# One small fold for each gather: splitting the second halving add of a DLRM tower's feature sums on GpSimd

## The chip, the cores and the metric

The kernel runs on one core of one Trainium2 chip. The metric is the device time of one execution in microseconds. Five engines matter: PE (TensorE, matrix products and transposes), DVE (VectorE), ACT (ScalarE), POOL (GpSimd) and SP (SyncE, which here only starts transfers). Each engine runs its own instructions in order; semaphores tie them together.

## What is computed

2048 samples look up 32 embedding rows of 64 numbers, one from each of 32 tables. For each of the 496 pairs of features i < j a bilinear form with a 64x64 matrix of its own is computed, and for each feature the sum of its 64 numbers. These 528 values and 16 dense ones go through a small network.

```python
e = jnp.stack([tbl_0[ids[:, 0]], ..., tbl_31[ids[:, 31]]], axis=1)      # (2048, 32, 64)
II, JJ = np.triu_indices(32, k=1)
z = jnp.sum(e, axis=-1)
outer = jnp.einsum('bpd,pde,bpe->bp', e[:, II, :], kernels, e[:, JJ, :])
h = jnp.concatenate([z, outer, dense_ctx], axis=1)
h = jnp.maximum(h @ W_top1 + b_top1, 0.0)
h = jnp.maximum(h @ W_top2 + b_top2, 0.0)
y = h @ W_top3
```

All is float32. The change touches only the way to `z`, the sums of single features.

## The kernel before

**Tiling.** The samples go in NQ = 8 slices (q = 0 to 7) of QB = 256, each of TILES = 2 tiles of 128 samples on the partitions. The features go in STAGES = 16 stages of two. A stage is fetched by GATHERS = 4 indirect DMAs (2 tiles x 2 features), each of 128 rows of 64 numbers, so there are 8 x 16 x 4 = 512 gathers. `gathered` holds GR = 16 stages, one slice, and the stages of slice q + 1 overwrite those of slice q.

**POOL** issues the gathers (line 267) and works on what landed. IN_FLIGHT = 4 gathers are under way. Ahead of gather k it runs `halve(k - 4)` (line 242), which adds the first 32 numbers of each landed row to the last 32 into `x_half`; it counts `x_halved`. After every second one it runs `fold` (line 250), which adds 16 and 16 numbers for the two features of one tile into `x_fold`; it counts `x_folded`. DVE finishes the sums from `x_fold` (`sum_x`, line 417, one instruction for one stage in slice 0, for two stages later). Ahead of a stage's first gather POOL waits until PE has transposed that stage of the slice before (`tr_filled`), and for the stages of turned blocks until the last product that reads them is made (`prod_ready`). The order of POOL's work is written out in its loop.

**PE** transposes the gathered stages (line 501) and ACT keeps them in `x_t` (line 313). A slice then has NE = 32 even steps (lines 569 and 571: matrices as weights, samples as columns) and NT = 32 turned steps (line 585: samples as weights, four matrices as 512 columns), one behind the other in turn from slice 1 on. Each writes one of MR = 3 buffers of `m_ps`, and PE waits for `prod_ready` of the step three back before it writes a buffer again. DVE multiplies each step's result: an even one by `x_t` into `prod` (line 433), which PE then sums over the partitions (line 599); a turned one by the gathered rows themselves, straight from `gathered` (line 455), which ACT (line 361) or DVE (line 463) sums.

**What waits for POOL.** The transposes of a stage, and the turned products. Turned steps 0 to 7 of a slice read block 1 (stages 4 to 7), 8 to 15 block 2 (stages 8 to 11), 16 to 31 block 3 (stages 12 to 15). The first product of a block waits until all stages up to the block's last are halved:

```python
if t == 0:
    dve.wait_ge(x_halved, (q * STAGES + first + COLS) * GATHERS)
dve.wait_ge(step_done, p + 1)
```

So in slice 7 the first product of block 1 waits for halving add (7 x 16 + 8) x 4 = 480, that of block 2 for 496, that of block 3 for 512; in slice 1 that of block 1 waits for the 96th, in slice 6 for the 416th. DVE's queue is in order, and the even products behind that product wait with it. The products of turned steps 0, 8 and 16 are made by DVE into `turned_dve`. The small network of slice q - 1 (lines 520, 526 and 532) runs between the steps of slice q; after the last slice it runs alone.

Of the kernel before, what the change touches and what calls it, by code (L numbers as in the profile page):

```python
# [5 lines left out]
B, F, D = 2048, 32, 64  # L6
DENSE, H1, H2 = 16, 512, 256
P = 128
NQ = 8
QB = B // NQ  # L10
TILES = QB // P
STAGES = F // 2
GATHERS = 2 * TILES
GR = STAGES
XR = 2 * STAGES
IN_FLIGHT = 4
# [122 lines left out]
def dlrm_tower(nc, ids, tables, kmat, dense_t, w1, b1, w2, b2, w3, out):  # L139
    fp32, i32 = mybir.dt.float32, mybir.dt.int32  # L140
    ALU = mybir.AluOpType
# [4 lines left out]
    with ctx:  # L146
        def sb(name, shape, dt=fp32):
            return ctx.enter_context(nc.sbuf_tensor(name, shape, dt))
# [4 lines left out]
        def sem(name):  # L153
            return ctx.enter_context(nc.semaphore(name))
# [1 line left out]
        k_sb = sb("k_sb", [P, NK, P])  # L156
        x_t = sb("x_t", [P, XR, QB])
        gathered = sb("gathered", [P, TILES, GR, 2 * D])
        x_half = sb("x_half", [P, TILES, 2, D // 2])
        x_fold = sb("x_fold", [P, GR, TILES, 2, D // 4])  # L160
        prod = sb("prod", [P, PR, 2, 2 * QB])
        turned_act = sb("turned_act", [P, BA, 2, COLS * P])
# [35 lines left out]
        x_halved = sem("x_halved")  # L198
        x_folded = sem("x_folded")
# [14 lines left out]
        def place(what, q, n):  # L214

            return PLACE[what, q, n] + 1

        def place_of_stage(q, a):

            return place("x", q, a - a % STAGES_AT_ONCE[q])  # L220
# [6 lines left out]
        @block.gpsimd  # L227
        def _(pool):
            nc.gpsimd.memset(ident[:], 0.0).then_inc(zeroed, 1)
            pool.wait_ge(zeroed, 1)  # L230
            nc.gpsimd.affine_select(out=ident[:], in_=ident[:], compare_op=ALU.not_equal, fill=1.0,
                                    base=0, pattern=[[-1, P]], channel_multiplier=1).then_inc(consts_ready, 1)
            pool.wait_ge(idx_loaded, 16)

            def halve(k):
                G, n = divmod(k, GATHERS)
                t, f = divmod(n, 2)
                at = gathered[:, t, G % GR, f * D:(f + 1) * D]
                pool.wait_ge(gather_landed[k % IN_FLIGHT], (k // IN_FLIGHT + 1) * 16)
                if k >= GATHERS:  # L240
                    pool.wait_ge(x_folded, (k - GATHERS) // 2 + 1)
                nc.gpsimd.tensor_tensor(x_half[:, t, f, :], at[:, 0:D // 2], at[:, D // 2:D], ALU.add).then_inc(x_halved, 1)  # L242

            def fold(j):

                G, t = divmod(j, TILES)
                pool.wait_ge(x_halved, 2 * j + 2)
                if t == 0 and G >= GR:
                    pool.wait_ge(x_summed, G - GR + 1)
                nc.gpsimd.tensor_tensor(x_fold[:, G % GR, t, :, :], x_half[:, t, :, 0:D // 4],  # L250
                                        x_half[:, t, :, D // 4:D // 2], ALU.add).then_inc(x_folded, 1)

            for k in range(NQ * STAGES * GATHERS):
                G, n = divmod(k, GATHERS)
                q, a = divmod(G, STAGES)
                t, f = divmod(n, 2)
                if k >= IN_FLIGHT:
                    halve(k - IN_FLIGHT)
                if k > IN_FLIGHT and (k - IN_FLIGHT) % 2 == 0:
                    fold((k - IN_FLIGHT) // 2 - 1)  # L260
                if n == 0 and G >= GR:
                    pool.wait_ge(tr_filled, place_of_stage(q - 1, a))
                    pool.wait_ge(x_halved, (G - GR + 1) * GATHERS)
                    if a // COLS in LAST_TURNED[q - 1]:

                        pool.wait_ge(prod_ready, (q - 1) * NS + LAST_TURNED[q - 1][a // COLS] + 1)
                nc.gpsimd.indirect_dma_start(  # L267
                    out=gathered[:, t, G % GR, f * D:(f + 1) * D], out_offset=None, in_=tables[2 * (STAGES - 1 - a) + f],
                    in_offset=bass.IndirectOffsetOnAxis(ap=idx[:, k:k + 1], axis=0),
                ).then_inc(gather_landed[k % IN_FLIGHT], 16)  # L270
            for k in range(NQ * STAGES * GATHERS - IN_FLIGHT, NQ * STAGES * GATHERS, 2):
                fold(k // 2 - 1)
                halve(k)
                halve(k + 1)
            fold(NQ * STAGES * TILES - 1)

        @block.sync
        def _(sp):
# [124 lines left out]
        def _(dve):  # L403
# [5 lines left out]

            def sum_x(q, a, n):  # L410
                G = q * STAGES + a
                dve.wait_ge(x_folded, (G + n) * TILES)
                if q >= 2 and a == 0:

                    dve.wait_ge(tr_filled, place("xsum", q - 2, 0))
                at = G % GR
                nc.vector.tensor_reduce(z_nat[:, q % 2, :, 2 * a:2 * a + 2 * n].rearrange("p t (s f) -> p s t f", f=2),
                                        x_fold[:, at:at + n, :, :, :], axis=AX.X, op=ALU.add).then_inc(x_summed, n)
# [49 lines left out]
            for q in range(NQ):  # L468
                for s, (kind, n) in enumerate(STEPS[q]):
                    if kind == "turned":  # L470
                        if BY_VECTOR[n] and len(waiting) == BD:
                            sum_turned(*waiting.pop(0))
                        turned_product(q, n)
                        if BY_VECTOR[n]:
                            waiting.append((q, n))
                        continue
                    for what, h, a in AHEAD.get((q, n), ()):
                        if what == "x":
                            sum_x(h, a, STAGES_AT_ONCE[h])
                    product(q, n)  # L480
                    if waiting and n % GROUP == GROUP - 1:
                        sum_turned(*waiting.pop(0))
# [4 lines left out]
        def _(pe):  # L487
# [70 lines left out]
            def multiply(q, e):  # L558
                p, at = q * NS + STEP_OF[q]["even", e], K_AT["even", e]
                if q == 0:  # L560
                    pe.wait_ge(k_loaded[K_OF[at]], 16)
                for a in range(STAGES):
                    if FIRST[a] == e and (a == STAGES - 1 or FIRST[a + 1] != e):

                        pe.wait_ge(tr_kept, place_of_stage(q, a))
                if p >= MR:
                    pe.wait_ge(prod_ready, p - MR + 1)
                for n, (a0, a1, _, _) in enumerate(EVEN[e]):
                    nc.tensor.matmul(m_ps[:, p % MR, 0, n * QB:(n + 1) * QB], k_sb[0:D, at + n, :], x_t[0:D, slot(q, a0), :],  # L569
                                     start=True, stop=True)  # L570
                    last = nc.tensor.matmul(m_ps[:, p % MR, 1, n * QB:(n + 1) * QB], k_sb[D:P, at + n, :], x_t[D:P, slot(q, a1), :],  # L571
                                            start=True, stop=True)
                last.then_inc(step_done, 1)
# [127 lines left out]
```

## Time and profile before

| | |
|---|---|
| median of 3 runs | 861.17 us (860.66 to 861.3) |
| the profiled execution | 861.3 us |
| its span (first to last instruction) | 859.5 us |
| mean granted clock of TensorE over the span | 0.982 |
| DMA | 28.77 MB, mean 33 GB/s |
| busiest POOL line | 267, the gathers: 512 of 958 ns, 490.3 us |
| POOL's adds | 242: 512 of 262 ns, 134.2 us; 250: 256 of 255 ns, 65.3 us |

The profile gives busy time for each engine, the chain of work that ended last, groups of instructions with what ended the idle time before them, and a timeline. A busy share is an average over the whole span; the timeline shows in what order and how tightly the instructions stand. The time outside the span is 861.3 - 859.5 = 1.8 us.

### The profile page before, as it was taken

The page shows a single profiled execution, that of the slowest core. Times are in us where ns is not written, and L with a number is a line of the kernel's source. Part 1 is how long each engine was busy: PE and PEld are TensorE (multiplying, and loading weights), DVE is VectorE, ACT ScalarE, POOL GpSimd, SP SyncE. Part 2 cuts the span into 40 slices and gives each one's busy share as a digit, 9 for nine tenths or more (in the row PEclk, how much of TensorE's full clock was granted, in tenths as well). Part 3 has the DMA queues.
Part 4 walks back from the last instruction along what each step waited for, and adds up shares of the span by engine and source line. Part 5 has one row for each costly group of instructions (what it writes and reads, how often), then busy time and mean ns, then how long its engine had stood idle before and what let it go on. Part 6 is the DMA issues. An engine that isn't in the chain of part 4 may idle for free.

```text
span 859.5 us, 20937 instructions
## 1 busy us (share of the span) xinstructions
PE 790.3 (92%) x5904; PEld 451.8 (53%) x5904; DVE 709.9 (83%) x684; ACT 685.3 (80%) x5281; POOL 677.1 (79%) x1286
## 2 busy tenths in 40 slices
PE   0269997899999999999999999999999999999997
PEld 0134443455555555555555555555555555555545
DVE  0139997798998889898998889988998889988980
ACT  0009989688897889888898889888898789978892
POOL 7888888888888888888888888888888888880000
PEclk9969999899999999999999999999999999999998
DMA  4553111111111111111111111111111111110000
GB/s 128 168 173 106 23 23 24 23 23 23 25 25 23 24 23 24 23 26 23 23 25 23 24 23 25 23 23 24 23 24 25 23 23 23 26 23 3 2 2 0
DMA packets 19971, 28.77 MB, mean 33 GB/s; under 512 B 8968, under 2 KB 9616, under 8 KB 18960
## 3 DMA queue, kind: packets, MB, share of 16 engines
q0 software_dynamic: 16384, 16.81, 10.9%
q1 hardware_dynamic: 3472, 10.63, 3.8%
q8 instruction: 47, 0.77, 0.4%
q14 instruction: 68, 0.56, 0.2%
HBM read 27.40 MB, written 0.01 MB: 32 GB/s over the span
## 4 chain that ended last, share of the span: by engine, by line
PE 63%; POOL 15%; ACT 8%; issue 7%; DVE 5%; DMA 0%; POOLq 0%; DVEq 0%
PE m_ps L585 20%; PE m_ps L569 18%; POOL gathered L267 11%; PE acc L599 9%; PE tr L520 8%; ACT turned_act L361 7%; POOL x_half L242 3%; PE tr L526 3%; PE tr L501 3%; DVE turned_act L455 2%; DVE prod L433 1%; POOL x_fold L250 1%; PE m_ps L520 1%; PE tr L532 1%; DVE z_turned L463 1%
## 5 line engine op out<-in xcount | busy, mean ns | idle before, releaser
L361 ACT ACTIVATE turned_act<-turned_act 128x64 f32<-128x64 f32 x2560 | 612.3, 243 | 23.6 <-DVE turned_act L455 23.6
L267 POOL DMA_INDIRECT gathered<-in_tbl,idx x512 | 490.3, 958 | 86.3 <-POOL x_fold L250 38.2
L361 ACT ACTIVATION_READ_ACCUMULATOR turned_act<-turned_act 128x1 f32 x2560 | 484.4, 189 | 0.0
L433 DVE TENSOR_TENSOR prod<-m_ps,x_t 128x1024 f32<-128x1024 f32 x256 | 310.8, 1215 | 3.0 <-PE m_ps L571 3.0
L569 PE MATMUL m_ps<-x_t,k_sb 64*128 64x256 f32 x1024 | 277.2, 392 | 13.7 <-DVE turned_act L455 7.1
L571 PE MATMUL m_ps<-x_t,k_sb 64*128 64x256 f32 x1024 | 277.5, 392 | 0.0
L585 PE MATMUL m_ps<-k_sb,x_t 64*128 64x512 f32 x1024 | 276.7, 618 | 0.1
L569 PEld LDWEIGHTS m_ps<-x_t,k_sb 64*128 64x128 f32 x1024 | 185.0, 189 | 132.3 <-issue 82.7
L455 DVE TENSOR_TENSOR turned_act<-m_ps,gathered 128x1024 f32<-128x1024 f32 x160 | 194.4, 1216 | 20.8 <-PE m_ps L585 20.8
L571 PEld LDWEIGHTS m_ps<-x_t,k_sb 64*128 64x128 f32 x1024 | 184.5, 189 | 0.0
L455 DVE TENSOR_TENSOR turned_dve<-m_ps,gathered 128x1024 f32<-128x1024 f32 x96 | 117.2, 1221 | 53.9 <-PE m_ps L585 43.3
L242 POOL TENSOR_TENSOR x_half<-gathered 128x32 f32<-128x32 f32 x512 | 134.2, 262 | 11.1 <-DMA gathered<-in_tbl,idx 1.9
L599 PE MATMUL acc<-prod,sel 128*32 128x256 f32 x2048 | 137.9, 387 | 0.0
L585 PEld LDWEIGHTS m_ps<-k_sb,x_t 64*128 64x128 f32 x1024 | 88.7, 187 | 57.4 <-issue 46.9
L463 DVE TENSOR_REDUCE z_turned<-turned_dve 128x16 f32<-128x1024 f32 x96 | 116.0, 1208 | 0.0
L501 PE MATMUL tr<-ident,gathered 128*128 128x128 f32 x256 | 45.5, 296 | 46.4 <-POOL x_half L242 46.4
L599 PEld LDWEIGHTS acc<-prod,sel 128*32 128x32 f32 x2048 | 53.7, 109 | 65.4 <-issue 27.4
L501 PEld LDWEIGHTS tr<-ident,gathered 128*128 128x128 f32 x256 | 27.4, 144 | 98.9 <-POOL x_half L242 66.8
L520 PE MATMUL tr<-z_sb,w_sb 128*128 128x256 f32 x280 | 67.9, 389 | 1.1 <-ACT z_sb L335 1.0
L313 ACT ACTIVATE x_t<-tr 128x512 f32<-128x512 f32 (+1 forms) x72 | 38.1, 530 | 37.8 <-PE tr L501 37.8
L250 POOL TENSOR_TENSOR x_fold<-x_half 128x32 f32<-128x32 f32 x256 | 65.3, 255 | 0.2
L520 PEld LDWEIGHTS tr<-z_sb,w_sb 128*128 128x128 f32 x280 | 50.9, 190 | 18.9 <-issue 8.6
(33 smaller groups left out, 160.6 us busy)
## 6 DMA issues: line engine op xcount, KB each, us to landing
gathered<-in_tbl,idx POOLq DMA_INDIRECT x512
k_sb<-in_kmat SPq DMA_DIRECT2D x7, 1024.0 KB, 4.8
w_sb<-in_w SPq DMA_DIRECT2D x1, 1280.0 KB
k_sb<-in_kmat SPq DMA_DIRECT2D x2, 256.0 KB, 3.4
k_sb<-in_kmat SPq DMA_DIRECT2D x1, 512.0 KB, 5.2
w_sb<-in_w SPq DMA_DIRECT2D x1, 512.0 KB
idx<-in_ids SPq DMA_DIRECT2D x1, 256.0 KB, 2.7
z_sb<-in_dense_t SPq DMA_DIRECT2D x8, 16.0 KB
```

Source lines behind the costliest of these rows:

```text
L242: nc.gpsimd.tensor_tensor(x_half[:, t, f, :], at[:, 0:D // 2], at[:, D // 2:D], ALU.add).then_inc(x_halved, 1)
L267: nc.gpsimd.indirect_dma_start(out=gathered[:, t, G % GR, f * D:(f + 1) * D], out_offset=None, in_=tables[2 * (STAGES - 1 - a) + f], in_of ...
L361: last = nc.scalar.activation(row, row, ACT.Copy, accum_out=z_turned[:, q % 2, t, 16 * c + n:16 * c + n + 1])
L433: nc.vector.tensor_tensor(prod[:, r % PR, :, :].rearrange("p u (e n) -> p u e n", e=2), m_ps[:, p % MR, :, :].rearrange("p u (e n) -> p u ...
L455: nc.vector.tensor_tensor(to, m_ps[:, p % MR, :, :], other, ALU.mult).then_inc(prod_ready, 1)
L463: nc.vector.tensor_reduce(z_turned[:, q % 2, t, 16 * c:16 * c + 16], turned_dve[:, (q * NTD + RANK[i]) % BD, :, :].rearrange("p f (u n) -> ...
L501: last = nc.tensor.transpose(tr[:, c, t * P:(t + 1) * P], gathered[:, t, (G + c) % GR, :], ident[:])
L520: last = nc.tensor.matmul(to, w1_sb[:, b, n * P:(n + 1) * P], z_sb[:, q % 2, b, :], start=(begin and b == blocks[0]), stop=(end and b == b ...
L569: nc.tensor.matmul(m_ps[:, p % MR, 0, n * QB:(n + 1) * QB], k_sb[0:D, at + n, :], x_t[0:D, slot(q, a0), :], start=True, stop=True)
L571: last = nc.tensor.matmul(m_ps[:, p % MR, 1, n * QB:(n + 1) * QB], k_sb[D:P, at + n, :], x_t[D:P, slot(q, a1), :], start=True, stop=True)
L585: last = nc.tensor.matmul(m_ps[:, p % MR, f, :], x_t[f * D:(f + 1) * D, slot(q, m), t * P:(t + 1) * P], k_sb[f * D:(f + 1) * D, at:at + CO ...
L599: last = nc.tensor.matmul(acc[c * 32:c * 32 + 32, 0:QB], sel[:, 30 - 2 * row:62 - 2 * row], prod[:, (q * NE + e) % PR, u, n * QB:(n + 1) * ...
```

## The change

`fold` runs once for each gather instead of once for each two. It adds 16 and 16 numbers of one feature of one tile, so there are 512 folds over 128x16 in place of 256 over 128x32. `x_half` shrinks from two tiles of two features to two slots of one feature, used in turn. `x_folded` counts 4 for a stage instead of 2, and the waits on it follow.

```diff
-        x_half = sb("x_half", [P, TILES, 2, D // 2])
+        x_half = sb("x_half", [P, 2, D // 2])
...
-                if k >= GATHERS:
-                    pool.wait_ge(x_folded, (k - GATHERS) // 2 + 1)
-                nc.gpsimd.tensor_tensor(x_half[:, t, f, :], at[:, 0:D // 2], at[:, D // 2:D], ALU.add).then_inc(x_halved, 1)
-
-            def fold(j):
-
-                G, t = divmod(j, TILES)
-                pool.wait_ge(x_halved, 2 * j + 2)
-                if t == 0 and G >= GR:
+                if k > 1:
+                    pool.wait_ge(x_folded, k - 1)
+                nc.gpsimd.tensor_tensor(x_half[:, k % 2, :], at[:, 0:D // 2], at[:, D // 2:D], ALU.add).then_inc(x_halved, 1)
+
+            def fold(k):
+                G, n = divmod(k, GATHERS)
+                t, f = divmod(n, 2)
+                pool.wait_ge(x_halved, k + 1)
+                if n == 0 and G >= GR:
                     pool.wait_ge(x_summed, G - GR + 1)
-                nc.gpsimd.tensor_tensor(x_fold[:, G % GR, t, :, :], x_half[:, t, :, 0:D // 4],
-                                        x_half[:, t, :, D // 4:D // 2], ALU.add).then_inc(x_folded, 1)
+                nc.gpsimd.tensor_tensor(x_fold[:, G % GR, t, f, :], x_half[:, k % 2, 0:D // 4],
+                                        x_half[:, k % 2, D // 4:D // 2], ALU.add).then_inc(x_folded, 1)
...
-                if k > IN_FLIGHT and (k - IN_FLIGHT) % 2 == 0:
-                    fold((k - IN_FLIGHT) // 2 - 1)
+                if k > IN_FLIGHT:
+                    fold(k - IN_FLIGHT - 1)
...
-            for k in range(NQ * STAGES * GATHERS - IN_FLIGHT, NQ * STAGES * GATHERS, 2):
-                fold(k // 2 - 1)
+            for k in range(NQ * STAGES * GATHERS - IN_FLIGHT, NQ * STAGES * GATHERS):
                 halve(k)
-                halve(k + 1)
-            fold(NQ * STAGES * TILES - 1)
+                fold(k - 1)
+            fold(NQ * STAGES * GATHERS - 1)
...
-                dve.wait_ge(x_folded, (G + n) * TILES)
+                dve.wait_ge(x_folded, (G + n) * GATHERS)
```

The middle of the program on POOL's queue, two gathers before (`x_half` is written by the halving add, `x_fold` by the fold):

```order
L267 DMA gathered<-in_tbl,idx 128x64
L242 TENSOR_TENSOR x_half<-gathered 128x32
L267 DMA gathered<-in_tbl,idx 128x64
L242 TENSOR_TENSOR x_half<-gathered 128x32
L250 TENSOR_TENSOR x_fold<-x_half 128x32
```

and two gathers of the same place on POOL after the change:

```order
L267 DMA gathered<-in_tbl,idx 128x64
L242 TENSOR_TENSOR x_half<-gathered 128x32
L250 TENSOR_TENSOR x_fold<-x_half 128x16
L267 DMA gathered<-in_tbl,idx 128x64
L242 TENSOR_TENSOR x_half<-gathered 128x32
L250 TENSOR_TENSOR x_fold<-x_half 128x16
```

A fold of half the size now stands behind each halving add, where a fold stood behind every second one.

The end of POOL's queue, from its last gather (the last halving adds release DVE's products of block 3 in slice 7), before:

```order
L267 DMA gathered<-in_tbl,idx 128x64
L250 TENSOR_TENSOR x_fold<-x_half 128x32
L242 TENSOR_TENSOR x_half<-gathered 128x32
L242 TENSOR_TENSOR x_half<-gathered 128x32
L250 TENSOR_TENSOR x_fold<-x_half 128x32
L242 TENSOR_TENSOR x_half<-gathered 128x32
L242 TENSOR_TENSOR x_half<-gathered 128x32
L250 TENSOR_TENSOR x_fold<-x_half 128x32
```

and after the change:

```order
L267 DMA gathered<-in_tbl,idx 128x64
L242 TENSOR_TENSOR x_half<-gathered 128x32
L250 TENSOR_TENSOR x_fold<-x_half 128x16
L242 TENSOR_TENSOR x_half<-gathered 128x32
L250 TENSOR_TENSOR x_fold<-x_half 128x16
L242 TENSOR_TENSOR x_half<-gathered 128x32
L250 TENSOR_TENSOR x_fold<-x_half 128x16
L242 TENSOR_TENSOR x_half<-gathered 128x32
L250 TENSOR_TENSOR x_fold<-x_half 128x16 x2
```

Behind the last gather stand five small folds in place of three. The order on PE, DVE, ACT and SP is the same as before.

## Rows read from the trace of the kernel before

**Rows 1.** Busy us (share) and instructions of each engine, from the page.

```profile
PE 790.3 (92%) x5904; PEld 451.8 (53%) x5904; DVE 709.9 (83%) x684; ACT 685.3 (80%) x5281; POOL 677.1 (79%) x1286
```

**Rows 2.** Engine busy times, clock and DMA in stretches of the span.

```profile
core 0: us, PE busy (x) PEld busy (x) DVE busy (x) ACT busy (x) POOL busy (x), PEclk, DMA share, GB/s
0.00:60.00 60.00, 17.51 (x84) 10.08 (x84) 9.13 (x18) 4.35 (x9) 49.83 (x97) 0.86 0.48 148
...
650.00:748.00 98.00, 97.21 (x744) 55.94 (x742) 88.60 (x85) 85.58 (x663) 86.13 (x165) 1.00 0.13 24
```

**Rows 3.** Timeline of POOL: start us, us, engine, line, operation, [idle before <-releaser].

```profile
401.25 0.96 POOL L267 DMA_INDIRECT gathered<-in_tbl,idx  x1 [0.16 <-POOL x_fold L250]
...
402.64 0.96 POOL L267 DMA_INDIRECT gathered<-in_tbl,idx  x1 [0.16 <-issue]
403.61 0.27 POOL L242 TENSOR_TENSOR x_half<-gathered 128x32 f32<-128x32 f32 x1
403.82 0.26 POOL L250 TENSOR_TENSOR x_fold<-x_half 128x32 f32<-128x32 f32 x1
404.24 0.95 POOL L267 DMA_INDIRECT gathered<-in_tbl,idx  x1 [0.16 <-POOL x_fold L250]
...
405.64 0.95 POOL L267 DMA_INDIRECT gathered<-in_tbl,idx  x1 [0.16 <-POOL x_half L242]
```

**Rows 4.** Timeline of POOL: halving adds 96, 416, 480, 496 and 512.

```profile
152.29 0.27 POOL L242 TENSOR_TENSOR x_half<-gathered 128x32 f32<-128x32 f32 x1
...
633.71 0.27 POOL L242 TENSOR_TENSOR x_half<-gathered 128x32 f32<-128x32 f32 x1
...
729.91 0.27 POOL L242 TENSOR_TENSOR x_half<-gathered 128x32 f32<-128x32 f32 x1
...
753.90 0.26 POOL L242 TENSOR_TENSOR x_half<-gathered 128x32 f32<-128x32 f32 x1
...
774.80 0.25 POOL L242 TENSOR_TENSOR x_half<-gathered 128x32 f32<-128x32 f32 x1 [0.34 <-DMA gathered<-in_tbl,idx]
```

**Rows 5.** Timeline of DVE: products of turned blocks 1 to 3.

```profile
152.59 1.23 DVE L455 TENSOR_TENSOR turned_dve<-m_ps,gathered 128x1024 f32<-128x1024 f32 x1 [7.96 <-POOL x_half L242]
...
641.24 1.22 DVE L455 TENSOR_TENSOR turned_dve<-m_ps,gathered 128x1024 f32<-128x1024 f32 x1
...
737.84 1.22 DVE L433 TENSOR_TENSOR prod<-m_ps,x_t 128x1024 f32<-128x1024 f32 x1
738.97 1.22 DVE L455 TENSOR_TENSOR turned_dve<-m_ps,gathered 128x1024 f32<-128x1024 f32 x1
...
764.02 1.22 DVE L455 TENSOR_TENSOR turned_dve<-m_ps,gathered 128x1024 f32<-128x1024 f32 x1
...
788.99 1.21 DVE L455 TENSOR_TENSOR turned_dve<-m_ps,gathered 128x1024 f32<-128x1024 f32 x1
```

**Rows 6.** Timeline of PE (the shapes behind the operation) around DVE's products.

```profile
153.87 0.79 PE L569 MATMUL m_ps<-x_t,k_sb 64*128 64x256 f32 x1 [3.69 <-DVE turned_dve L455]
...
157.59 0.72 PE L501 MATMUL tr<-ident,gathered 128*128 128x128 f32 x4
...
742.14 0.48 PE L569 MATMUL m_ps<-x_t,k_sb 64*128 64x256 f32 x1
...
744.07 0.66 PE L501 MATMUL tr<-ident,gathered 128*128 128x128 f32 x4
...
768.41 0.38 PE L569 MATMUL m_ps<-x_t,k_sb 64*128 64x256 f32 x1
```

**Rows 7.** Timeline of POOL at the start of the span.

```profile
0.25 0.10 POOL L693 MEMSET const-float32-0.0<- 128x1 f32 x1 [0.25 <-issue]
0.28 0.10 POOL L693 MEMSET const-float32-1.0<- 128x1 f32 x1
...
0.74 0.20 POOL L229 MEMSET ident<- 128x128 f32 x1 [0.29 <-POOLq L693]
```

**Rows 8.** Stretches around the stall of slice 1; columns as in rows 2.

```profile
153.00:156.00 3.00, 2.13 (x10) 1.79 (x12) 3.00 (x4) 0.00 (x0) 2.65 (x6) 0.50 0.13 22
```
## The prediction, made before the changed kernel ran

> **What bounds the kernel now.** The page's busy shares come first [rows 1]: PE 92%, POOL 79%. Read alone they say that PE is the bound and POOL has a fifth of the span to spare. The stretches of one slice's length correct this [rows 2]: in the first 60 us PE works 17.5 us while POOL works 49.8; from then on PE works 97.2 of 98 us, and POOL still works 86. So I read POOL instruction by instruction [rows 3]. Between a gather and the next instruction there is almost nothing, and what is idle is 0.16 us ahead of each gather. Two gathers, two halving adds and one folding add fill 401.25 to 404.24, 2.99 us, without a wait for anybody. POOL is 79% busy and yet never free until its last halving add ends at 775.05 [rows 4]. The reader is to see that a share of busy time hides this.
>
> Then the race between the two. Per slice of 256 rows, PE's rhythm is read at DVE's first product of turned block 1: 641.24 in slice 6, 738.97 in slice 7, so 97.73 us [rows 5]. POOL's is read at the last halving add that this product waits for: the 416th ends at 633.98, the 480th at 730.18, so 96.2 us [rows 4]. POOL is the faster by only 1.5 us a slice. In slice 1 it is not ahead at all: the product starts at 152.59 after 7.96 us of idling for the 96th halving add, which starts at 152.29 and ends at 152.56 [rows 4, 5]. Hence the slack of that product: 0.0 us in slice 1, 7.3 in slice 6 (641.24 - 633.98), 8.8 in slice 7 (738.97 - 730.18). Block 2 in slice 7: 764.02 - 754.16 (the 496th) = 9.9 us; block 3: 788.99 - 775.05 (the 512th) = 13.9 us [rows 4, 5]. The transposes are less tight: PE's second one after that product starts at 744.07 [rows 6] on stages whose adds were ended at 730.18, 13.9 us of slack. DVE's turned products are where a slower POOL is felt first.
>
> **The change, part by part.** Gathers, halving adds, and everything on PE, DVE, ACT and SP stay. The smaller x_half frees memory and nothing else. The waits keep their distance: a fold still stands behind the halving add that follows its own input, and its input was ended one gather earlier (0.96 us), so neither wait holds. DVE's column sums wait for a whole stage's folds, and the last of those stands where the old one stood. This is costed at nothing, since only waits already met change.
>
> What is added is 256 instructions on POOL: 512 folds of 128x16 in place of 256 of 128x32. **Price of the old fold.** Gather to gather takes 1.60 us with a fold between (402.64 to 404.24), and 1.39 or 1.40 without (401.25 to 402.64, 404.24 to 405.64) [rows 3]. The old fold costs 0.205 us of POOL's time, less than the 0.26 us that its row shows, since it starts before the add ahead of it has ended.
>
> **Price of the new one.** No row shows an add over 16 elements. Upper bound: the size costs nothing, 0.205 us, since a fold and a halving add take the same 0.26 us. Lower bound: all is size, 0.10 us. Between them the memsets help [rows 7]: one element takes 0.10 us, 128 take 0.20, so 0.8 ns per element for one stream, 13 ns for 16 elements; an add moves three streams (two in, one out), 38 ns at the same rate. I take 32 ns, near the second, since an add reads twice. The new fold: 0.205 - 0.032 = 0.173 us. A pair of gathers grows by 2 x 0.173 - 0.205 = 0.141 us.
>
> The Trainium skill (GPSIMD Engine Reference, section 3.1) puts a two-input add on this engine at about 2.6 cycles an element at 1.2 GHz, because both inputs share one read port. By an estimate from this page, 16 elements are 35 ns, a pair grows by 0.135 us and the time is 883 us. The nearest row, the memset, has one stream and shows 0.8 ns; no row here shows 2.2.
>
> By the duration in its row the old fold would cost 0.26 us [rows 3], and a pair would grow by 0.26 - 0.064 = 0.196 us. I go by the spacing of the starts, as it is what the next gather sees. The Trainium skill says the same (Perfetto Trace Analysis, GPSIMD Engine Instruction): a POOL instruction's span is unreliable and is to be timed by start-to-start spacing. By the durations the sum would give 898 us.
>
> **The sum.** The 496th halving add stands behind 248 pairs, so it comes 248 x 0.141 = 35.0 us later. Of this, 9.9 us is the slack of block 2's product in slice 7. A further part is absorbed on PE. The new wait sits in DVE's queue ahead of the product at 764.02; behind it stand the even products, the column sums and z_turned, and ACT and PE wait for those. But PE has three m_ps buffers and notices only when it needs the product's own buffer back, three steps on: that step starts at 768.41 [rows 6] and the product ends at 765.24, 3.2 us to spare. At block 1 it is 742.14 against 740.19, 1.9 us. DVE runs back to back there (1.13 us from start to start, 737.84 to 738.97, and no idle time [rows 5]) and can't make up at once, so I take 1.8 us. Delay: 35.0 - 9.9 - 1.8 = 23.3 us. Block 1 gives 240 x 0.141 - 8.8 - 1.9 = 23.1, block 3 gives 256 x 0.141 - 13.9 - 1.8 = 20.4: the three nearly tie, and block 2 decides. From there to the end the work is PE's and unchanged. The profiled run took 861.3 us, its span 859.5, and the median is 861.2, so the sum is made on 861.3: 861.3 + 23.3 = **884.6 us**. POOL's cycle per slice becomes 96.2 + 32 x 0.141 = 100.7 us against PE's 97.7; PE is to idle some 3 us in each slice from the second on.
>
> **Rivals.**
> (a) The fold's size is nearly free. Both 128x32 adds taking the same time shows nothing on this, so only the memset's slope speaks against. 13 ns saved gives 0.179 us a pair, 861.3 + 44.4 - 11.7 = 894; nothing saved gives 50.8 - 11.7, 900.4.
> (b) Size costs more than the three streams say: 50 ns saved is 0.105 us a pair, 26.0 - 11.7, 875.6; beyond that down to 863.
> (c) The clock. After the stalls of slice 1, the last of 3.69 us, the granted clock was 0.50 of full speed, which is 1.2 GHz [rows 6, 8], and PE took 3.72 us (153.87 to 157.59) for the even and the turned step that take 1.93 at full clock (742.14 to 744.07). If the new idle time of slice 7 does the same, 1.8 us comes on top: 886.4. Against it: PE is to idle 3 us a slice, in slice 1 it was more.
> (d) POOL's lead hides it. PE is 92% busy and POOL has ended 84 us ahead of the span. The lead would hide it if a pair grew by less than 1.5 us / 32 = 0.048 us: the wait of slice 1 would move by 48 x 0.048 = 2.3 us at most and never come back. It asks for a new fold of 0.126 us or less, with 79 ns saved, twice what three streams give. About 862.
> (e) Faster. POOL can overlap small instructions: the three memsets of one element start 0.03 us apart though each lasts 0.10 [rows 7]. If the small folds ran in the shadow of the adds ahead like this, 0.03 us each, a pair would take 2 x (1.395 + 0.03) = 2.85 us instead of 2.99, and the product of slice 1 would be released 48 x 0.14 = 6.7 us earlier out of its wait of 7.96: about 855. It decides where a new fold costs less than 0.10 us. Against it: the old fold overlaps the add ahead by 0.05 us only, and the gather behind it still starts 0.16 us after its end.
>
> **How the numbers follow.** Forecast, 20 to 50 ns saved by the halved size: 0.57, from 875.6 to 891. (a) 0.18, (b) below 875.6 0.08, (c) 0.08, (d) 0.04, (e) 0.05. The range 875.5 to 900.5 takes in the forecast, (a) and (c), 0.83. Slower by over 0.2% (about what a measurement can tell from no change) 0.91, within 0.2% 0.04, faster 0.05.
>
> **What the changed profile would show.** POOL's gathers are 1.57 us apart throughout (1.395 + 0.173), with a fold in front of each; its last instruction ends near 811; DVE idles for x_half ahead of block 1's product in every slice from the second on, 4 to 5 us, of which PE feels 3, and about 2 us at blocks 2 and 3, of which PE feels nothing; the slice's period is near 100.7 us at both PE and POOL. The gathers' spacing settles (a), (b) and (e). Wrong is the reading if the period stays at 97.7 us with POOL later, if a gather begins to wait for PE (prod_ready or tr_filled), or if the gathers take other than 0.96 us.

## The result, and the profile after

The changed kernel takes 889.73 us (median, 887.84 to 890.86) against 861.19 us before: a ratio of 1.0336, 95% interval 1.0321 to 1.035. It is 28.5 us slower; 23.3 were forecast. The profiled execution took 892.97 us, more than any of the timed ones, with a span of 891.2 us against 859.5: 31.7 us more. The profiled one is accounted for first, the timed ones behind it, in the part on the prediction.

Page of the changed kernel: span, busy times, the chain that ended last by engine, and POOL's three groups (answers to [rows 1]).

```profile
span 891.2 us, 21195 instructions
...
PE 798.0 (90%) x5904; PEld 453.2 (51%) x5904; DVE 711.1 (80%) x684; ACT 685.9 (77%) x5281; POOL 716.0 (80%) x1542
...
POOL 38%; PE 36%; issue 12%; ACT 7%; DVE 5%; DMA 2%; POOLq 1%; DVEq 0%
...
L267 POOL DMA_INDIRECT gathered<-in_tbl,idx x512 | 491.9, 961 | 90.7 <-POOL x_fold L250 77.5
...
L242 POOL TENSOR_TENSOR x_half<-gathered 128x32 f32<-128x32 f32 x512 | 135.0, 264 | 11.1 <-DMA gathered<-in_tbl,idx 1.5
...
L250 POOL TENSOR_TENSOR x_fold<-x_half 128x16 f32<-128x16 f32 x512 | 115.9, 226 | 0.0
```

PE has the same 5904 matmuls. Its share fell to 90%. POOL leads the chain that ended last with 38%; before, it had 15%. The small fold takes 226 ns where the old one took 255, so 16 elements fewer save 29 ns; I had taken 32.

Stretches of the changed kernel, the start and about one slice (columns as in [rows 2]).

```profile
0.00:60.00 60.00, 16.21 (x78) 9.23 (x80) 7.80 (x17) 4.36 (x9) 50.09 (x108) 0.89 0.47 147
652.00:752.00 100.00, 96.74 (x734) 54.81 (x732) 87.79 (x84) 84.66 (x655) 87.31 (x189) 1.00 0.12 22
```

PE is busy 96.7 of 100 us where it was 97.2 of 98, and POOL 87.3: PE now has about 3 us of idle time a slice.

Timeline of POOL in the changed kernel, one gather with its adds and the next (answers to [rows 3]).

```profile
402.66 0.96 POOL L267 DMA_INDIRECT gathered<-in_tbl,idx  x1 [0.16 <-POOL x_fold L250]
403.63 0.27 POOL L242 TENSOR_TENSOR x_half<-gathered 128x32 f32<-128x32 f32 x1
403.84 0.24 POOL L250 TENSOR_TENSOR x_fold<-x_half 128x16 f32<-128x16 f32 x1
404.23 0.96 POOL L267 DMA_INDIRECT gathered<-in_tbl,idx  x1 [0.16 <-POOL x_fold L250]
```

402.66 to 404.23 is 1.57 us a gather, which was the forecast to the digit. A fold now stands in front of every gather, and POOL is again idle only for the 0.16 us. Over the whole run the median of a pair of gathers is 3.146 us against 2.996 before, 0.150 more where 0.141 was forecast.

Timeline of DVE in the changed kernel: the first product of block 1 in slices 1, 5, 6 and 7, then those of blocks 2 and 3 in slice 7 (answers to [rows 5]).

```profile
159.56 1.22 DVE L454 TENSOR_TENSOR turned_dve<-m_ps,gathered 128x1024 f32<-128x1024 f32 x1 [10.03 <-POOL x_half L242]
...
567.79 1.23 DVE L454 TENSOR_TENSOR turned_dve<-m_ps,gathered 128x1024 f32<-128x1024 f32 x1 [4.66 <-POOL x_half L242]
...
668.46 1.23 DVE L454 TENSOR_TENSOR turned_dve<-m_ps,gathered 128x1024 f32<-128x1024 f32 x1 [2.85 <-POOL x_half L242]
...
770.94 1.22 DVE L454 TENSOR_TENSOR turned_dve<-m_ps,gathered 128x1024 f32<-128x1024 f32 x1 [4.61 <-POOL x_half L242]
...
796.10 1.23 DVE L454 TENSOR_TENSOR turned_dve<-m_ps,gathered 128x1024 f32<-128x1024 f32 x1
...
820.97 1.21 DVE L454 TENSOR_TENSOR turned_dve<-m_ps,gathered 128x1024 f32<-128x1024 f32 x1
```

From slice 1 on, the product of block 1 waits for POOL in every slice. Slice 5 to slice 6 is 100.67 us, against 97.73 before and 100.7 forecast. Slice 6 to slice 7 is 102.48, and its wait is 4.61 us instead of 2.85: here something came on top, which the forecast did not have. It is visible on POOL between 704.96 and 708.32.

Timeline of POOL in the changed kernel between those two products (start, length, and in brackets the idle time before).

```profile
704.96 0.96 POOL L267 DMA_INDIRECT gathered<-in_tbl,idx  x1 [0.16 <-POOL x_fold L250]
705.93 0.27 POOL L242 TENSOR_TENSOR x_half<-gathered 128x32 f32<-128x32 f32 x1
706.14 0.23 POOL L250 TENSOR_TENSOR x_fold<-x_half 128x16 f32<-128x16 f32 x1
708.32 0.96 POOL L267 DMA_INDIRECT gathered<-in_tbl,idx  x1 [1.95 <-DVE prod L432]
```

Gather 443 (counted from 0, in stage 14 of slice 6) starts 1.95 us behind the fold ahead of it instead of 0.16. The releaser in the brackets, a product of DVE, is the profile's guess; by the code this gather waits for no product, and the same gap stands at gathers 113, 223 and 333. They are 110 gathers apart, and each spacing is 1.8 us longer than its neighbours'. The kernel before has gaps at the same four gathers, of 0.9, 0.3, 0.9 and 0.3 us; I had not looked for them.

### The profile page after: what moved, and what is told of

Read it like the earlier page. It is cut to its first block, busy times and chain, and to the rows that moved or that the text cites. A ratio compares the mean times of both kernels' runs of the same rounds, so it can differ in the third digit from the quotient of the medians.

```text
span 891.2 us, 21195 instructions
## 1 busy us (share of the span) xinstructions
PE 798.0 (90%) x5904; PEld 453.2 (51%) x5904; DVE 711.1 (80%) x684; ACT 685.9 (77%) x5281; POOL 716.0 (80%) x1542
## 4 chain that ended last, share of the span: by engine, by line
POOL 38%; PE 36%; issue 12%; ACT 7%; DVE 5%; DMA 2%; POOLq 1%; DVEq 0%
POOL gathered L267 24%; PE m_ps L584 11%; PE m_ps L568 10%; POOL x_half L242 8%; ACT turned_act L360 6%; POOL x_fold L250 6%; PE tr L519 5%; PE acc L598 5%; DVE turned_act L454 2%; DVE turned_dve L454 2%; DMA gathered<-in_tbl,idx 1%; PE tr L525 1%; PE tr L500 1%; PE m_ps L519 1%; DVE prod L432 1%
## 5 line engine op out<-in xcount | busy, mean ns | idle before, releaser
L584 PE MATMUL m_ps<-k_sb,x_t 64*128 64x512 f32 x1024 | 280.2, 625 | 0.3
L454 DVE TENSOR_TENSOR turned_dve<-m_ps,gathered 128x1024 f32<-128x1024 f32 x96 | 117.4, 1223 | 87.3 <-POOL x_half L242 44.3
L250 POOL TENSOR_TENSOR x_fold<-x_half 128x16 f32<-128x16 f32 x512 | 115.9, 226 | 0.0
```

Of the source, the lines that this page charges most:

```text
L250: nc.gpsimd.tensor_tensor(x_fold[:, G % GR, t, f, :], x_half[:, k % 2, 0:D // 4], x_half[:, k % 2, D // 4:D // 2], ALU.add).then_inc(x_fol ...
L454: nc.vector.tensor_tensor(to, m_ps[:, p % MR, :, :], other, ALU.mult).then_inc(prod_ready, 1)
L584: last = nc.tensor.matmul(m_ps[:, p % MR, f, :], x_t[f * D:(f + 1) * D, slot(q, m), t * P:(t + 1) * P], k_sb[f * D:(f + 1) * D, at:at + CO ...
```

## The experiments

Times are medians, ratios are to the kernel before run on the same chip. "A pair" is the median of two gathers' spacing in the profiled run. The edits are shortened to the lines that matter.

**Does the size of a fold count, or only their number?** One fold for each gather, over 32 elements; its output goes to a scratch, so the feature sums are not computed.

```diff
-nc.gpsimd.tensor_tensor(x_fold[:, G % GR, t, f, :], x_half[:, k % 2, 0:D // 4], x_half[:, k % 2, D // 4:D // 2], ALU.add)
+nc.gpsimd.tensor_tensor(fold_to[:, G % (GR // 2), t, f, :], x_half[:, k % 2, :], x_half[:, k % 2, :], ALU.add)
```

> One fold for each gather as in the changed kernel, but over 32 elements instead of 16 (it writes 32 numbers into a scratch of half as many stages, so the feature sums are not the reference's). My theory: a fold costs 0.205 us at 32 elements and 0.178 at 16, so a pair of gathers takes 3.20 us instead of 3.146 and the time is 889.7 + 240 x 0.055 = about 903 us. Rival (a), the fold's size is free: a pair stays at 3.15 us and the time at about 890 us.

897.3 us, ratio 1.0434 (1.0417 to 1.0451); a pair takes 3.173 us. The group on its page:

```profile
L250 POOL TENSOR_TENSOR fold_to<-x_half 128x32 f32<-128x32 f32 x512 | 123.8, 242 | 0.0
```

Size counts, but less than expected: 242 ns and not 255, 16 more than the small fold's 226. Its two inputs are the same row, which the real fold's are not; whether that is why, I did not try. A size that costs nothing is excluded. But 16 ns for 16 elements is near the 13 ns of rival (a), so this run doesn't exclude all of (a). What does is the real fold: 226 against 255 ns, and a pair 0.141 to 0.150 us longer where (a) asks for 0.179 or more.

**Their number or their place?** Two folds over 16 elements in a row where the old one stood.

```diff
-nc.gpsimd.tensor_tensor(x_fold[:, G % GR, t, :, :], x_half[:, t, :, 0:D // 4], x_half[:, t, :, D // 4:D // 2], ALU.add)
+for f in range(2):
+    last = nc.gpsimd.tensor_tensor(x_fold[:, G % GR, t, f, :], x_half[:, t, f, 0:D // 4], x_half[:, t, f, D // 4:D // 2], ALU.add)
+    last.then_inc(x_folded, 1)
```

> 512 folds over 16 elements as in the changed kernel, but two in a row where the one old fold stood; everything else as before. My theory, the number of folds counts and not their place: a pair of gathers takes 3.15 us as in the changed kernel, time 888 to 891 us. Rival, what costs is a fold standing alone behind each halving add and in front of each gather, and a second one right behind the first is overlapped: a pair takes 3.0 to 3.05 us, time 862 to 870 us.

884.62 us, ratio 1.0283 (1.0266 to 1.03), a pair 3.137 us. The folds cost as much in a row as apart (0.141 us a pair), so their number counts and not their place. But the time is 5 us below the changed kernel's, below what I expected, and the gaps at the gathers 110 apart are 0.76, under 0.25, 0.73 and under 0.25 us. So the changed kernel loses in a second way that has nothing to do with the number of folds.

**Is the slack read rightly?** Small folds, one for each gather, only in the first four slices, or only in the last four (x_half as before).

```diff
+def small(k):
+    return k // GATHERS // STAGES < NQ // 2      # the other run: >= NQ // 2
```

> Small folds, one for each gather, in slices 0 to 3 only; slices 4 to 7 fold as before. My theory of the slack: POOL's lateness is 128 x 0.150 = 19.2 us from the end of slice 3 on, plus about 2.5 us of longer stalls; the product of block 1 in slice 4 has 4.4 us of slack, some 1 us is absorbed: +16 us, about 877 us. Rival, every added fold costs the same wherever it stands: +14 us, about 875 us, and the same as with the small folds in the last four slices.

> Small folds, one for each gather, in slices 4 to 7 only; slices 0 to 3 fold as before. My theory of the slack: at the product of block 1 in slice 7 POOL is 112 x 0.150 = 16.8 us late plus about 2.5 us of longer stalls, less 8.8 us of slack and about 0.5 us absorbed: +10 us, about 871 us, 6 us less than with the same number of small folds in the first four slices. Rival, every added fold costs the same wherever it stands: +14 us, about 875 us.

874.04 us (ratio 1.0153, 1.0136 to 1.017) with the small folds early, 868.19 us (1.0091, 1.0075 to 1.0108) with them late. The same 128 more folds cost 13.4 us in one place and 7.5 in the other. The timeline of DVE, block 1's product in slices 4 and 7, early folds:

```profile
458.87 1.22 DVE L464 TENSOR_TENSOR turned_dve<-m_ps,gathered 128x1024 f32<-128x1024 f32 x1 [0.47 <-POOL x_half L242]
...
752.07 1.22 DVE L464 TENSOR_TENSOR turned_dve<-m_ps,gathered 128x1024 f32<-128x1024 f32 x1
```

and late folds:

```profile
446.17 1.22 DVE L464 TENSOR_TENSOR turned_dve<-m_ps,gathered 128x1024 f32<-128x1024 f32 x1
...
746.11 1.22 DVE L464 TENSOR_TENSOR turned_dve<-m_ps,gathered 128x1024 f32<-128x1024 f32 x1 [2.61 <-POOL x_half L242]
```

and slice 4 in the trace before:

```profile
445.79 1.21 DVE L455 TENSOR_TENSOR turned_dve<-m_ps,gathered 128x1024 f32<-128x1024 f32 x1
```

With early folds the product of slice 4 just waits, for 0.47 us, 13.1 us later than in the trace before, and slice 7 waits for nothing: POOL wins 1.5 us a slice again, but what is lost is lost. With late folds the product of slice 4 is within 0.4 us of where it was, and 2.6 us of waiting stand in slice 7. An added POOL instruction costs its full time where POOL is behind and nothing until the slack is used. Both came out 3 us below my figures. I had put in the long gaps and 0.150 us a pair; these kernels have short gaps, and their pairs grow by 0.141. With that and nothing absorbed the slack alone gives 128 x 0.141 - 4.4 = 13.6 us and 112 x 0.141 - 8.8 = 7.0 us.

**Why are the gaps long in the changed kernel?** It differs from these by x_half: two rows of 32 instead of four, and a halving add that waits for the fold of two gathers ago instead of four. Three runs take this apart.

```diff
-x_half = sb("x_half", [P, 2, D // 2])
+x_half = sb("x_half", [P, 4, D // 2])            # all three; the first uses two rows still
-x_half[:, k % 2, ...]
+x_half[:, k % 4, ...]                            # second and third
-if k > 1: pool.wait_ge(x_folded, k - 1)
+if k > 3: pool.wait_ge(x_folded, k - 3)          # third only
```

> The changed kernel with x_half allocated in its old size (four rows of 32) but only two rows used, so that every tensor behind it lies where it lay before. Theory A, the addresses are what makes POOL's long gaps 1.8 us instead of 0.8 and a pair of gathers 3.146 instead of 3.127 us: both shrink to those values and the time falls to 882 to 885 us. Theory B, the two rows used in turn or the tighter wait do it: nothing changes, about 890 us.

> The changed kernel with four rows of x_half used in turn, but with its wait unchanged (a halving add still waits for the fold of two gathers before). Theory B1, rewriting a row that was read one gather ago costs: gaps 0.8 us, a pair 3.127 us, time 882 to 885 us. Theory B2, the tight wait costs: as the changed kernel, 1.8 us gaps, about 890 us. Theory A (addresses) gives 882 to 885 us here too and in the run with the padding alone.

> The changed kernel with four rows of x_half used in turn and the wait loosened to the fold of four gathers before. All three theories (addresses, reuse of a row, tight wait) give gaps of 0.8 us, a pair of 3.127 us and 882 to 885 us; if it stays at 890 us, the smaller buffer is not the cause and something else parts the changed kernel from the mixed ones.

890.05 us with the padding (ratio 1.034, 1.0325 to 1.0356), 889.83 with four rows and the tight wait (1.0342, 1.0326 to 1.0357), 883.03 with the loose wait (1.0265, 1.0249 to 1.0281). Only the wait matters, and with it go 6.8 us. A pair takes 3.137 or 3.138 us in all three. Timeline of POOL with the loose wait, at gathers 113 and 443:

```profile
179.54 0.96 POOL L267 DMA_INDIRECT gathered<-in_tbl,idx  x1 [0.16 <-issue]
180.52 0.26 POOL L242 TENSOR_TENSOR x_half<-gathered 128x32 f32<-128x32 f32 x1
180.73 0.22 POOL L250 TENSOR_TENSOR x_fold<-x_half 128x16 f32<-128x16 f32 x1
182.00 0.96 POOL L267 DMA_INDIRECT gathered<-in_tbl,idx  x1 [1.05 <-issue]
...
699.97 0.23 POOL L250 TENSOR_TENSOR x_fold<-x_half 128x16 f32<-128x16 f32 x1
700.41 0.96 POOL L267 DMA_INDIRECT gathered<-in_tbl,idx  x1 [0.21 <-POOL x_fold L250]
```

1.05 us of idle time at gather 113 instead of 2.00, 0.21 instead of 1.95 at gather 443. The other two runs have 1.8 us at all four places, as the changed kernel.

The cross-check puts the tight wait into the kernel before.

```diff
-if k >= GATHERS: pool.wait_ge(x_folded, (k - GATHERS) // 2 + 1)
+if k > 2: pool.wait_ge(x_folded, (k - 1) // 2)
```

> The kernel before with one change, a halving add waits for the last fold issued ahead of it, as in the changed kernel. Theory: POOL's gaps at gathers 113, 223, 333 and 443 grow from 0.9 and 0.3 us to 1.8 us each, 4 to 5 us in all, a pair of gathers stays at 2.996 us; the first gap is behind the 96th halving add, where POOL has no slack, and the later ones fall into slack that grows: the time rises by less than 1 us. Rival, every microsecond of gap costs one: about 865 us.

862.17 us, ratio 1.0006 (0.9997 to 1.0016): no difference that can be measured. Timeline of POOL at gather 223, where before it idled for 0.49 us:

```profile
339.91 0.96 POOL L267 DMA_INDIRECT gathered<-in_tbl,idx  x1 [0.16 <-POOL x_fold L250]
340.89 0.26 POOL L242 TENSOR_TENSOR x_half<-gathered 128x32 f32<-128x32 f32 x1
343.23 0.96 POOL L267 DMA_INDIRECT gathered<-in_tbl,idx  x1 [2.08 <-DVE prod L433]
```

All four gaps are 1.9 us now, and the time hardly moves: they use up slack (8.8 us at block 1 of slice 7 before, 2.65 now; a part of that is the 0.3% by which all of POOL was slower in this profile). The wait alone is nearly free, and the folds alone, with the loose wait, cost 22.5 us; together they cost 28.5, since the folds had taken the slack that would have hidden the gaps.

**Does the clock take part (rival c)?** Extra matrix products on PE, into an unused half of the acc bank, where PE waits for block 1's product.

```diff
+if q and e == 2:
+    pe.wait_ge(z_kept, q * NB)
+    for _ in range(10):                          # the second run: 5
+        nc.tensor.matmul(acc[:, 256:512], k_sb[:, 0, :], x_t[:, slot(q - 1, 15), :], start=True, stop=True)
```

> The changed kernel with ten extra matrix products of 256 columns on PE (into an unused half of the acc bank), in slices 1 to 7 ahead of even step 2, where PE waits for DVE's product of block 1. Theory of the clock: in slice 7 the granted clock stays at 1.00 behind the wait, the transpose of stages 6 and 7 starts 3.6 us behind DVE's product instead of 4.6, and the kernel is about 1 us faster than the changed one, 888 to 889 us, in spite of 70 more matrix products. Rival, the loss there is not the clock's: the same or up to 1 us slower.

> As the run with ten extra products, but with five (each took 0.44 us there, so these take 2.2 us and fit into the 2.7 us for which PE is idle in slice 7). Theory of the clock: the granted clock stays at 1.00 behind the wait, the transpose of stages 6 and 7 in slice 7 starts 4.0 us or less behind DVE's product of block 1 instead of 4.6, and the kernel takes 888.5 to 889.5 us. Rival, the loss there is not the clock's: 4.6 us again and 890 us or more.

Ten: 893.18 us (ratio 1.0374, 1.0358 to 1.0391). A miss of the sizing: ten took 4.4 us, more than the wait, and the kernel became slower. Five: 889.76 us (1.0334, 1.032 to 1.0348), the changed kernel's time. The stretch around the wait of slice 7, changed kernel (the clock is the third number from the end):

```profile
771.00:774.00 3.00, 1.78 (x10) 1.45 (x12) 3.00 (x3) 0.00 (x0) 2.64 (x6) 0.78 0.11 22
774.00:778.00 4.00, 4.00 (x28) 1.78 (x30) 4.00 (x6) 2.41 (x18) 3.48 (x9) 0.74 0.15 28
```

and with five extra products:

```profile
768.00:771.00 3.00, 2.66 (x16) 1.74 (x14) 2.35 (x3) 0.62 (x3) 2.64 (x7) 1.00 0.11 22
771.00:774.00 3.00, 2.46 (x16) 1.39 (x16) 3.00 (x5) 0.70 (x6) 2.64 (x7) 1.00 0.11 22
```

Timeline of PE with five extra products: the products, the first step behind the wait, the transpose of stages 6 and 7, that of stages 8 and 9.

```profile
767.26 2.32 PE L568 MATMUL acc<-x_t,k_sb 128*128 128x256 f32 x10
769.93 0.48 PE L572 MATMUL m_ps<-x_t,k_sb 64*128 64x256 f32 x1 [0.34 <-DVE turned_dve L454]
...
772.21 0.66 PE L500 MATMUL tr<-ident,gathered 128*128 128x128 f32 x4
...
787.20 0.66 PE L500 MATMUL tr<-ident,gathered 128*128 128x128 f32 x4
```

The clock stays at 1.00 instead of falling to 0.78 and 0.74, and the transpose starts 3.56 us behind DVE's product (768.65) instead of 4.60. The run with the padding, which has the same waits and no extra products, has a clock of 0.85 and 0.75 there and the transpose 4.72 us behind, so it is the products that change this. No gain is seen in the time: the two forecasts lay 0.5 us apart and the runs spread over 2.8 us, so the medians alone can't decide, but the trace does. The transpose of stages 8 and 9 comes 787.20 - 768.65 = 18.55 us behind the product here and 18.56 in the changed kernel (789.50, shown below, - 770.94): the lost 1.04 us are made up by then. And block 2's product comes 25.10 and 25.16 us behind block 1's, at once behind halving add 496, which in the changed kernel is

```profile
795.81 0.26 POOL L242 TENSOR_TENSOR x_half<-gathered 128x32 f32<-128x32 f32 x1
```

and ends at 796.07, 0.03 us ahead of the product at 796.10; DVE had been idle for only 0.02 us. So my expectation of a gain holds for the stretch and misses for the kernel.

**The other way: fewer folds.** One fold over 64 elements for a stage, x_half holding two stages; and none at all, with eight stages of x_half and DVE's column sums adding 32 numbers.

```diff
+nc.gpsimd.tensor_tensor(x_fold[:, G % GR, :, :, :], x_half[:, G % 2, :, :, 0:D // 4], x_half[:, G % 2, :, :, D // 4:D // 2], ALU.add)
```

```diff
-dve.wait_ge(x_folded, (G + n) * TILES)
+dve.wait_ge(x_halved, (G + n) * GATHERS)
-x_fold[:, at:at + n, :, :, :], axis=AX.X, op=ALU.add
+x_half[:, at:at + n, :, :, :], axis=AX.X, op=ALU.add     # at = G % (GR // 2)
```

> The other way: one fold over 64 elements for a stage of four gathers, in place of two over 32; x_half holds two stages. The same sums. My theory: a fold over 64 elements costs 0.205 + 32 x 0.0009 = 0.23 us (slope from the folds over 16 and 32 elements), a pair of gathers takes 2.91 us instead of 2.996, the product of block 1 in slice 1 comes 48 x 0.09 = 4 us earlier out of its wait of 7.96: about 857 us. Rival, a fold costs its elements (0.41 us): no change. Rival, the last stages' folds come later and delay DVE's column sums in slice 0: slower by 1 to 3 us.

> No fold on POOL at all: x_half holds eight stages and DVE's column sums add 32 numbers instead of 16 (same sums). My theory: a pair of gathers takes 2.80 us, the product of block 1 in slice 1 comes 48 x 0.2 = 9.8 us earlier, more than its wait of 7.96 us, and DVE's 72 column sums grow by some 0.1 us each in its idle time: 852 to 856 us. Rival, DVE's longer sums sit on the path: no better than the 857 us of one fold a stage.

857.27 us with one fold a stage (ratio 0.9961, 0.9947 to 0.9975) and 855.8 us with none (0.9939, 0.9926 to 0.9952). Both beat the kernel before, by little; the two intervals overlap, so which of the two is better is not shown. The group of the folds over 64 (count, busy us, mean ns of one), and the timeline of DVE at block 1's product in slice 1, with one fold a stage:

```profile
L248 POOL TENSOR_TENSOR x_fold<-x_half 128x64 f32<-128x64 f32 x128 | 41.4, 324 | 0.1
```

```profile
148.52 1.23 DVE L452 TENSOR_TENSOR turned_dve<-m_ps,gathered 128x1024 f32<-128x1024 f32 x1 [6.91 <-POOL x_half L242]
```

and with none:

```profile
143.75 1.23 DVE L439 TENSOR_TENSOR turned_dve<-m_ps,gathered 128x1024 f32<-128x1024 f32 x1 [2.84 <-POOL x_half L240]
```

The product of slice 1 comes 4.1 and 8.8 us earlier than before (152.59), and its wait is 6.91 and 2.84 us, against 7.96. One fold a stage costs 0.27 us of POOL's time (four gathers take 5.858 us, and 5.587 without folds), not the expected 0.23. Without folds 5 of the 8.8 us are lost again until slice 7, where the product comes only 3.8 us earlier (735.17 against 738.97). DVE's column sums take 381 ns instead of 262 and the slice's period is 98.2 us instead of 97.7; that the one makes the other was not tried. What remains to gain on POOL is little: without folds it idles for over 8 us in each slice from slice 3 on, held by the eight stages of x_half.

## Why the prediction was right in its direction and its range, and where its steps failed

**What bounds the kernel.** Held. POOL was never free before, was 1.5 us a slice faster, and DVE's product of block 1 was the first to feel it. The runs with early and late folds show the slack as it was read.

**Price of the small fold.** Held. In the profiled run 0.150 us more a pair, in the three runs that split the buffer and in the one with two folds in a row 0.141, the forecast. All of POOL runs 0.3% slower in the profiled run (a gather takes 961 ns on its page, 958 on the page of the run with the loose wait). By an estimate from the Trainium skill's 2.6 cycles an element (GPSIMD Engine Reference, section 3.1) it would be 35 ns for 16 elements. The profiles show 255 - 226 = 29 ns, a little below that, and 324 - 255 = 69 ns for the next 32, 2.2 ns an element, which agrees.

**"The waits keep their distance ... neither wait holds", costed at nothing, and "the smaller x_half frees memory and nothing else".** Failed, and this is the larger miss. The distance was not kept: a halving add waited for the fold of four gathers before and now waits for that of two. The wait was never the last thing before an add in the steady rhythm, as I argued, but it lengthened the gaps at four gathers from 2.4 us in all to 7.3, and took 6.8 us of time (889.8 against 883.0 us). In the profiles 768.68 - 762.87 = 5.8 us of it stand at block 1's product of slice 7; the rest is in the last 25 us, which vary with the clock (below). I had read four gathers near 401 us and taken them for all. The 512 starts of the gathers, spaced, would have shown the four gaps.

**"A further part is absorbed on PE", 1.8 to 1.9 us.** Failed. Timeline of PE in the changed kernel behind the product of block 1, in slice 6 and in slice 7:

```profile
669.74 0.48 PE L568 MATMUL m_ps<-x_t,k_sb 64*128 64x256 f32 x1 [0.97 <-DVE turned_dve L454]
...
672.02 0.66 PE L500 MATMUL tr<-ident,gathered 128*128 128x128 f32 x4
673.13 0.48 PE L568 MATMUL m_ps<-x_t,k_sb 64*128 64x256 f32 x1 [0.45 <-DVE turned_act L454]
...
772.22 0.48 PE L568 MATMUL m_ps<-x_t,k_sb 64*128 64x256 f32 x1 [2.73 <-DVE turned_dve L454]
...
775.54 0.68 PE L500 MATMUL tr<-ident,gathered 128*128 128x128 f32 x2
...
789.50 0.66 PE L500 MATMUL tr<-ident,gathered 128*128 128x128 f32 x4
```

In slice 6 PE's first step behind the product waits 0.97 us for a DVE wait of 2.85, so 1.9 us are indeed absorbed; the transpose of stages 6 and 7 comes 3.56 us behind the product, where before it came 5.10 [rows 5, 6]. But the next even step waits again, 0.45 us for DVE, which makes its products back to back. The transpose of stages 8 and 9 comes 789.50 - 770.94 = 18.56 us behind the product; before it was 18.54 (738.97 to the row here, of the trace before):

```profile
757.51 0.66 PE L501 MATMUL tr<-ident,gathered 128*128 128x128 f32 x4
```

It is 18.53 to 18.56 us in slices 2 to 7 of both kernels. Three buffers delay the stall and don't shorten it: DVE is idle for 2.8 to 2.9 us between the products of blocks 1 and 2 in either kernel, so it worked nothing off. With it goes my figure for DVE's waits: 2.9 us at block 1 instead of 4 to 5 where no long gap came in between (4.6 where one did), and under 0.3 at blocks 2 and 3 instead of 2, but for slices 1 and 6 (1.9 to 2.1).

**The sum, for the profiled run, at block 1 of slice 7.** Forecast: 240 x 0.141 = 33.8, slack -8.8, absorbed -1.9, so 23.1. Measured: 240 x 0.150 = 36.0, longer gaps 4.5 (8.5 of excess at five places against 4.0, one at gather 42 among them), slack -8.8, absorbed 0. That is 31.7; the product came 32.0 us later (770.94 against 738.97), and the span grew by 31.7. From this product to the last turned one it is 95.1 us from start to start in the kernel before, the changed one and the run with the loose wait alike, so block 1 of slice 7 decides; block 2 nearly ties, as said.

**The same sum for the timed runs.** The run with four rows and the tight wait has their time (889.83 us) and a pair of 3.137 us. Timeline of DVE, its product of block 1 in slice 7:

```profile
768.68 1.22 DVE L454 TENSOR_TENSOR turned_dve<-m_ps,gathered 128x1024 f32<-128x1024 f32 x1 [4.36 <-POOL x_half L242]
```

240 x 0.141 = 33.8, longer gaps 4.7, slack -8.8: 29.7, and the product came 768.68 - 738.97 = 29.7 us later. The last 25 us were 1.3 us shorter than before, which leaves the 28.4 by which its span grew (887.9 against 859.5). With the loose wait the gaps are 1.3 us shorter than before: 23.7, measured 23.9 at the product. That this is near the forecast is in part luck: 1.9 us were taken off that nothing absorbed, and the gaps got 1.3 us shorter, which was not foreseen. The changed kernel lies 5 us above the forecast, and its longer gaps (4.7) and the 1.9 us are more than that; the shorter end takes 1.3 back.

**Rivals.** (a) and (b) are excluded by the fold's 226 ns and its spacing. (c) happened, a clock of 0.74 to 0.78 behind the wait of slice 7, and cost nothing that can be seen: the next transposes come after 18.56 us, as with a clock of 1.00. (d) and (e) asked for a new fold under 0.126 and 0.10 us; it takes 0.173 to 0.178 of POOL's time. What was not among the rivals is what came: a wait that is met and still costs.

## What to carry to other kernels

An engine that is 79% busy can be the bound: read its instructions one behind the other, and compare the period of the work it feeds with its own. Slack is to be tracked by slice, since the same added work cost 13.4 us early and 7.5 us late. When a buffer shrinks, its wait is not free just because it is always met: here a wait with two gathers of distance cost 6.8 us more than one with four, on an engine that had no slack. Give a wait on the engine's own earlier result as much distance as the memory allows.

## What the runs showed of the hardware

**Gaps at fixed gathers.** POOL pauses before gathers 113, 223, 333 and 443, 110 apart, whether 2.25, 2.5 or 3 instructions go with a gather. When the halving add in front of the gather waits for the fold issued last, all four pauses are 1.8 to 1.9 us (one of them 2.1 in the run with wide folds). With a looser wait they are 1.0 us or less, and some vanish: with the loose wait and with one fold a stage those at 223 and 443 are under 0.1 us. Without folds none of the four is seen. That fits a fixed piece of work on POOL's issuing side that it can do ahead when no wait holds it; this is not shown, and what the work is stays open.

**The last 25 us vary by 3 us with the clock.** From the last turned product to the end takes 25.5 us in the profile of before, 25.2 in that of the changed kernel, 22.5 with the loose wait, for the same instructions. All 14 profiles fall into three groups: 22.5 us where the mean granted clock of this stretch was 1.00, 24.0 to 24.2 at 0.93, 25.1 to 25.5 at 0.86 or 0.87. Stretches of 7 us from 6 us behind that product (the clock is the third number from the end), before:

```profile
840.00:847.00 7.00, 6.10 (x16) 4.72 (x17) 0.00 (x0) 1.23 (x3) 0.00 (x0) 0.53 0.00 0
```

and in the changed kernel (from 5 us behind it) and with the loose wait:

```profile
871.00:878.00 7.00, 5.11 (x13) 3.91 (x14) 0.00 (x0) 1.93 (x10) 0.00 (x0) 0.55 0.00 0
```

```profile
864.00:871.00 7.00, 6.20 (x30) 5.31 (x31) 0.00 (x0) 1.67 (x5) 0.00 (x0) 1.00 0.00 0
```

The granted clock is 0.53 and 0.55 (1.2 GHz for most of it) and 1.00. PE has short waits there, for DVE and for ACT between the layers of the small network. Of the 6.8 us between the tight and the loose wait up to 1.7 may be this, as in their two profiles (24.2 and 22.5 us); the gaps in the profiles account for 6.

**A fold's size.** 226, 255 and 324 ns for 16, 32 and 64 elements; in POOL's time, by the spacing of the gathers, 0.17, 0.20 and 0.27 us. By an estimate from these, some three quarters of a fold's 255 ns over 32 elements is not its size.
